# Three up-projections of an MLP's first rows, computed inside the last attention slot

### Which function is being tuned?

```python
x = _L0_xattn_ref(x, ctx_2048, mask, ...)      # 16 heads of 32, context of 361 rows, tanh gate
...
out = out @ cproj_w + cproj_b
hidden = out + residual                        # second attention layer ends here
residual = hidden
y = layer_norm(hidden, ln2_w, ln2_b)
y = jax.nn.gelu(y @ fc_w + fc_b, approximate=True)
y = y @ proj_w + proj_b
return residual + y
```

### Which lines change?

Up-projections 0, 1 and 2 of the first group become work items "U" of slot 31, at head steps 9 to 14. Their sums are copied by VectorE from PSUM to the memory that held the context (`ctx_in`, now owned by the part that both blocks share), and gelu reads them there. The statistics of the rows move from steps 12 to 15 of slot 30 to steps 7 to 10, the scaling from steps 1 and 2 of slot 31 to 14 and 15 of slot 30, and the four turns from steps 3, 6, 9 and 12 of slot 31 to two at step 3 and two at step 5, in two banks. The rows are loaded ahead of the weight pieces. The split of pieces 2 and 3 moves from the head of the MLP block to steps 4 and 5 of slot 32. In the MLP block the first group starts with up-projection 3 and then goes on with the down-projections; up-projection 4 comes just ahead of down-projection 3, as before.

```diff
@@ -70,10 +70,12 @@
-FIRST_SPLIT_AT = {(NS - 2, 9): 0, (NS - 2, 10): 1}
-FIRST_STATS_AT, FIRST_AGGR_AT = {(NS - 2, 12): 0, (NS - 2, 13): 1, (NS - 2, 14): 2, (NS - 2, 15): 3}, (NS - 1, 0)
-FIRST_SCALE_AT = {(NS - 1, 1): (0, 1), (NS - 1, 2): (2, 3)}
-FIRST_T_AT = {3: 0, 6: 1, 9: 2, 12: 3}
+FIRST_SPLIT_AT = {(NS - 2, 11): 0, (NS - 2, 12): 1, (NS, 4): 2, (NS, 5): 3}
+FIRST_STATS_AT, FIRST_AGGR_AT = {(NS - 2, 7): 0, (NS - 2, 8): 1, (NS - 2, 9): 2, (NS - 2, 10): 3}, (NS - 2, 11)
+FIRST_SCALE_AT = {(NS - 2, 14): (0, 1), (NS - 2, 15): (2, 3)}
+FIRST_T_AT = {3: (0, 1), 5: (2, 3)}
+EARLY = 3
+LAST_WORK = WORK[:5] + (("U", 0, 0, {9: 4, 10: 8}), ("U", 1, 0, {11: 6, 12: 6}), ("U", 2, 0, {13: 6, 14: 6}), WORK[8])
 PARTS = 3
@@ -131,7 +133,7 @@
-    return FIRST_WORK if s.at == -1 else WORK
+    return FIRST_WORK if s.at == -1 else LAST_WORK if s.at == NS - 1 else WORK
@@ -191,7 +193,7 @@
-        ctx_any = sb("ctx_in", [128, KT * D])
+        ctx_any = mlp_start.ctx_any
         ctx_in = ctx_any[0:KR, :].rearrange("p (k d) -> p k d", k=KT)
@@ -225,6 +227,10 @@
         mixed = ps("mixed", [128, 512])
+
+        def first_bank(c):
+
+            return side if c % 2 == 0 else work[:, 1, :]
@@ -385,12 +391,12 @@
+                    sp.wait_ge(x_stored, 16 * (B + MG))
+                    mlp_start.load_rows(sp, hidden, 0)
                     for i in (0, 1):
...
                         sp.dma_start(dst[:, :], src).then_inc(mlp_start.consts_in, 16)
-                    sp.wait_ge(x_stored, 16 * (B + MG))
-                    mlp_start.load_rows(sp, hidden, 0)
@@ -501,11 +507,12 @@
                     if s.at == NS - 1 and h in FIRST_T_AT:
-                        if FIRST_T_AT[h] == 0:
-                            act.wait_ge(k_made, G * NS)
-                            act.wait_ge(v_made, KT * NS)
-                            act.wait_ge(mlp_start.consts_in, 16 * 4)
-                        mlp_start.turned_to_hi(act, side, 0, FIRST_T_AT[h])
+                        for c in FIRST_T_AT[h]:
+                            if c == 0:
+                                act.wait_ge(k_made, G * NS)
+                                act.wait_ge(v_made, KT * NS)
+                                act.wait_ge(mlp_start.consts_in, 16 * 4)
+                            mlp_start.turned_to_hi(act, first_bank(c), 0, c)
                     for c in chunks_at(n, h):
@@ -535,8 +542,12 @@
                     if (s.at, h) in FIRST_SPLIT_AT:
-                        act.wait_ge(q_made, NS)
-                        mlp_start.split_hi(act, FIRST_SPLIT_AT[s.at, h], w_hi["q"], w_stage)
+                        i = FIRST_SPLIT_AT[s.at, h]
+                        if i // 2 == 0:
+                            act.wait_ge(q_made, NS)
+                        else:
+                            act.wait_ge(v_made, KT * NS)
+                        mlp_start.split_hi(act, i, w_hi[WN[i // 2]], w_stage)
                     if (s.at, h) in SPLIT_AT:
@@ -586,7 +597,8 @@
                     if s.at == NS - 1 and h - 1 in FIRST_T_AT:
-                        mlp_start.turned_to_32(dve, side, 0, FIRST_T_AT[h - 1])
+                        for c in FIRST_T_AT[h - 1]:
+                            mlp_start.turned_to_32(dve, first_bank(c), 0, c)
                     for c in chunks_at(n, h - 1):
@@ -614,6 +626,9 @@
                                 dve.tensor_tensor(q32[:, :], work[0:T, bank, :], q_bias[:, :], ALU.add).then_inc(q_done, 1)
+                        if kind == "U":
+                            dve.wait_ge(mlp_start.early_made, k + 1)
+                            dve.tensor_copy(mlp_start.early[:, k, :], work[:, bank, 0:MG * T]).then_inc(mlp_start.early_kept, 1)
                         if kind == "O":
@@ -663,7 +678,8 @@
                     if (s.at, h - 1) in FIRST_SPLIT_AT:
-                        mlp_start.split_lo(dve, FIRST_SPLIT_AT[s.at, h - 1], w_hi["q"], w_lo["q"], w_stage)
+                        i = FIRST_SPLIT_AT[s.at, h - 1]
+                        mlp_start.split_lo(dve, i, w_hi[WN[i // 2]], w_lo[WN[i // 2]], w_stage)
                     if (s.at, h) in FIRST_STATS_AT:
@@ -696,6 +712,9 @@
                     y = s.step(ahead)
+                    if kind == "U":
+                        pe.wait_ge(mlp_start.early_kept, k + 1)
+                        return
                     if y.real:
@@ -706,6 +725,23 @@
                 if not y.real or h not in steps:
+                    return
+                if kind == "U":
+                    if h == min(steps):
+                        if k < 2:
+                            pe.wait_ge(mlp_start.y32_done, C)
+                        bank_free(s, i)
+                        pe.wait_ge(mlp_start.w_lo_done, 2)
+                    f = slice(k * 128, (k + 1) * 128)
+                    pairs = [(w_hi["q"][:, c, f], w_lo["q"][:, c, f], mlp_start.turned_hi[:, c, :], mlp_start.turned_lo[:, c, :]) for c in range(C)]
+
+                    def rows_ready(c):
+                        pe.wait_ge(mlp_start.yT_done, c + 1)
+
+                    first = sum(count for step, count in steps.items() if step < h)
+                    last = pieces(work[:, work_bank(s, i), 0:MG * T], pairs, first, first + steps[h], rows_ready if k == 0 else None)
+                    if h == max(steps):
+                        last.then_inc(mlp_start.early_made, 1)
                     return
@@ -767,13 +803,15 @@
                         last.then_inc(xT_made, 1)
-                    if s.at == NS - 1 and h in FIRST_T_AT:
-
-                        if FIRST_T_AT[h] == 0:
+                    for c in FIRST_T_AT.get(h, ()) if s.at == NS - 1 else ():
+
+                        if c == 0:
                             pe.wait_ge(qT_done, NS)
+                        elif c == 1:
+                            pe.wait_ge(kT_done, G * NS)
                         else:
-                            pe.wait_ge(mlp_start.y32_done, FIRST_T_AT[h])
-                        mlp_start.turn(pe, side, 0, FIRST_T_AT[h])
+                            pe.wait_ge(mlp_start.y32_done, c - 1)
+                        mlp_start.turn(pe, first_bank(c), 0, c)
                     for c in chunks_at(n, h) if n.layer == 0 else ():
@@ -828,6 +866,8 @@
         self.turned32 = sb("turned32", [128, 2, MG * T])
+        self.ctx_any = sb("ctx_in", [128, KT * D])
+        self.early = self.ctx_any[:, 0:EARLY * MG * T].rearrange("p (k n) -> p k n", k=EARLY)
         self.x_out = sb("x_out", [T, D])
@@ -836,6 +876,7 @@
         self.w_in = [sem(f"mlp_w_in{i}") for i in range(4)]
+        self.early_made, self.early_kept = sem("early_made"), sem("early_kept")
         self.w_hi_done, self.w_lo_done = sem("mlp_w_hi_done"), sem("mlp_w_lo_done")
@@ -1024,9 +1065,13 @@
                 for k in range(FC):
-                    act.wait_ge(up_made, FC * g + k + 1)
+                    if first(g) and k < EARLY:
+                        act.wait_ge(m.early_kept, k + 1)
+                    else:
+                        act.wait_ge(up_made, FC * g + k + 1 - EARLY)
                     at_least(act, h_done, FC * g + k - 1)
-                    act.activation(h32[:, k % 2, :], up[:, k % 2, 0:N], ACT.Gelu_apprx_tanh, bias=m.f_bias[:, k:k + 1]).then_inc(gelu_done, 1)
+                    src = m.early[:, k, :] if first(g) and k < EARLY else up[:, k % 2, 0:N]
+                    act.activation(h32[:, k % 2, :], src, ACT.Gelu_apprx_tanh, bias=m.f_bias[:, k:k + 1]).then_inc(gelu_done, 1)
                     act.wait_ge(gelu_done, FC * g + k + 1)
@@ -1035,15 +1080,13 @@
                         if c == 0:
-                            act.wait_ge(up_made, FC * (g + 1))
+                            act.wait_ge(up_made, FC * (g + 1) - EARLY)
                         m.turned_to_hi(act, turned[:, c % 2, :], g + 1, c)
...
-            for i in (2, 3):
-                m.split_hi(act, i, w_hi[i // 2], stages)
             groups(act, body)
@@ -1080,8 +1123,6 @@
-            for i in (2, 3):
-                m.split_lo(dve, i, w_hi[i // 2], w_lo[i // 2], stages)
             groups(dve, body)
@@ -1093,7 +1134,7 @@
                 for i, (w, v) in enumerate(todo):
-                    if k == 0 and i % 3 == 0:
+                    if k == (EARLY if first(g) else 0) and i % 3 == 0:
                         pe.wait_ge(m.yT_done, C * g + i // 3 + 1)
@@ -1124,8 +1165,10 @@
             def body(g, more=False):
+                if first(g):
+                    project_up(g, EARLY)
                 for k in range(FC + 1):
-                    if k < FC:
+                    if k < FC and not (first(g) and k <= EARLY):
                         project_up(g, k)
```

### What did one profiled run look like?

The page is one execution under the profiler, slowest core; times in us unless marked ns, Lnnn a source line. Parts: engine busy times, 40 slices in busy tenths (PEclk is TensorE's granted clock), DMA queues, the critical chain, the costliest instruction groups (busy, mean ns, idle before and its releaser), DMA issues. The chain is left out here.

```text
span 1446.1 us, 32506 instructions
## 1 busy us (share of the span) xinstructions
PE 1400.7 (97%) x10624; PEld 1222.3 (85%) x10624; DVE 906.7 (63%) x2844; ACT 882.2 (61%) x2219; POOL 255.3 (18%) x291
## 2 busy tenths in 40 slices
PE   4899999999999999999999999999998899999998
PEld 3788888888888888788888888888887699999997
DVE  4677777777777777787777677777777554232311
ACT  4677777777776777676666666667666553232322
POOL 2222222222222222122212111111111101010100
PEclk9999999999999999999999999999999799999999
DMA  7877777777777778777777777778778250202010
GB/s 177 151 127 120 117 119 125 123 122 123 123 126 123 124 140 181 152 119 122 138 132 133 126 118 125 126 127 127 128 145 145 76 162 14 57 6 62 1 45 23
DMA packets 113630, 163.77 MB, mean 113 GB/s; under 512 B 14686, under 2 KB 86366, under 8 KB 113566
## 3 DMA queue, kind: packets, MB, share of 16 engines
q1 hardware_dynamic: 113566, 162.93, 63.2%
HBM read 62.23 MB, written 9.83 MB: 50 GB/s over the span
## 5 line engine op out<-in xcount | busy, mean ns | idle before, releaser
L474 ACT ACTIVATE p<-p,p_min 100x361 f32<-100x361 f32 x512 | 306.5, 599 | 200.1 <-DVE p_min L582 196.5
L582 DVE CUSTOM_DVE_ANT_0 p<-scores,mask_add 100x361 f32<-100x361 f32 x512 | 264.9, 517 | 9.1 <-PE scores L747 9.0
L801 PEld LDWEIGHTS turned<-ident,p 100*121 100x121 f32 x1536 | 224.2, 186 | 44.0 <-issue 13.8
L532 ACT COPY pT<-turned 121x300 f32<-121x300 f32 x512 | 208.4, 407 | 83.2 <-PE turned L801 82.0
L801 PE MATMUL turned<-ident,p 100*121 100x100 f32 x1536 | 252.7, 274 | 5.9 <-DVE p L642 5.1
L560 DVE RECIPROCAL p_rec<-p_sum 100x1 f32<-100x1 f32 x512 | 82.1, 160 | 261.1 <-PE scores L747 242.0
L642 DVE TENSOR_SCALAR p<-p,p_rec 100x361 f32<-100x361 f32 x512 | 241.7, 472 | 0.3
L747 PE MATMUL scores<-k_st,q_st 96*100 96x362 f32 x512 | 200.3, 391 | 3.1 <-DMA q_st<-qT_hi 2.4
L688 PE MATMUL work<-turned_hi,wk_hi 128*128 128x362 f32 x512 | 170.1, 332 | 1.3 <-POOL turned_lo L415 1.3
L688 PE MATMUL work<-turned_lo,wk_hi 128*128 128x362 f32 x512 | 169.5, 331 | 0.0
L688 PE MATMUL work<-turned_hi,wk_lo 128*128 128x362 f32 x512 | 168.5, 329 | 0.0
(11 more groups left out here) (167 smaller groups left out, 2788.8 us busy)
## 6 DMA issues: line engine op xcount, KB each, us to landing
k_st<-kT_hi SPq DMA_DIRECT2D x256, 181.0 KB, 5.9
k_st<-kT_lo SPq DMA_DIRECT2D x128, 181.0 KB, 7.1
q_st<-qT_hi SPq DMA_DIRECT2D x64, 200.0 KB, 5.3
ctx_in<-in_ctx SPq DMA_DIRECT2D x16, 726.0 KB
ctx_in<-in_ctxT SPq DMA_DIRECT2D x16, 726.0 KB
q_st<-qT_lo SPq DMA_DIRECT2D x32, 200.0 KB, 5.1
hidden<-x_out SPq DMA_DIRECT2D x32, 200.0 KB
stage<-in_fc_w SPq DMA_DIRECT2D x8, 512.0 KB, 6.8
```

The source lines that it names most:

```text
L474: act.activation(p[:, h % 4, 0:S], p[:, h % 4, 0:S], ACT.Exp, bias=p_min[:, h % 4:h % 4 + 1], scale=-1.0, accum_out=p_sum[:, h % 4:h % 4 + ...
L532: act.copy(pT[:, g % 2, :, j, :], turned[0:KR, hh % 2, 0:KT * T].rearrange("p (k t) -> p k t", k=KT)).then_inc(pT_done, 1)
L582: dve.tensor_tensor_reduce(out=p[:, h % 4, 0:S], in0=scores[0:T, h % 2, 0:S], in1=mask_add[:, s.odd, :], scale=-SCALE, scalar=BIG, op0=ALU ...
L801: last = pe.transpose(turned[0:KR, hh % 2, k * T:(k + 1) * T], p[:, hh % 4, k * KR:(k + 1) * KR], ident[0:T, 0:T])
```

### How long did it take before?

| what | value |
|---|---|
| time, median of 3 runs | 1449.27 us |
| time of the profiled execution | 1447.84 us |
| its span in the profile | 1446.1 us |
| TensorE busy, over the span | 1400.7 us (97%) |
| VectorE busy, over the span | 906.7 us (63%) |
| ScalarE busy, over the span | 882.2 us (61%) |
| TensorE busy in 1110 to 1120 / 1120 to 1130 / 1130 to 1140 / 1140 to 1150 us | 6.32 / 8.62 / 7.11 / 8.00 us of 10 |
| granted TensorE clock in the same four stretches | 0.83 / 0.80 / 0.50 / 0.85 |
| TensorE busy and clock, 1170 to 1200 us (MLP) | 30.00 us of 30, 1.00 |

### What was expected?

TensorE bounds the MLP, a chain between TensorE, VectorE and ScalarE the last slot's second half. The MLP's head gains about 4 us, the slot comes out even: -4 to -4.5 us, 1445.0 us, range 1441 to 1448.5.

### Faster or slower?

The edit hardly moved the run time (-0.31%).

The changed kernel takes 1445.28 us (median of 22 runs, 1442.97 to 1450.16) against 1449.41 us before (22 runs): a ratio of 0.9969 with a 95% interval of 0.996 to 0.9977, that is 3.3 to 5.8 us less. Timed a second time it took 1445.04 us, 0.996 (0.9945 to 0.9974). Its profiled execution took 1444.91 us, with a span of 1443.0 us.

A forecast was written before the change was run, and what follows sets the result against it.

The forecast's parts named there:

- MLP bound by TensorE at full clock: In the MLP at the kernel's end, TensorE is busy without a gap at full clock; no size of its own.
- 6.6 us leave the head: MLP's head: three up-projections leave it, about 6.6 us in all at the dense spacing of 0.18 us a matmul.
- Some 2.5 us are lost again: MLP's head: gelu 2 waits behind the split of pieces 4 and 5; some 2.5 us lost, about 4 us gained.
- the predicted hold: MLP block: down-projection 2 comes about 9.9 us after entry, behind gelu 2; TensorE would be there at about 7.7.
- the table load that delays gelu 0: MLP block's entry: a table load of 1.28 us before the first gelu, counted in TensorE's time.
- The last slot comes out even: Last slot: +1.5 us in steps 9 to 15 against about 1.5 us given back by the clock; no net change.
- Steps 9 to 15 of slot 31 were to grow by 1.5 us: Last slot, steps 9 to 15: 36 matmuls plus own work need about 11.2 us of TensorE instead of 9.8, so +1.5.
- The clock was to give back about 1.5: Last slot: the clock stays up through the dense steps, giving back about 1.5 us in mixing, turns and last O.
- The longer bubble at the paired turns: Last slot, steps 3 and 5: two turns at once lengthen the bubble by about 0.5 us.
- the row scaling: Last slot, steps 1 and 2: VectorE loses the row scaling there, about -0.5 us.

### Why was the prediction right, and where it was right by chance?

The time came as forecast, 4.5 us less by the ratio against 4 to 4.5, but the sum was put together from the wrong parts, and that they add up to nearly the same is luck. The forecast had the whole gain come from three up-projections that leave the MLP's head (-4 to -4.5 us), and a last slot that comes out even. In the traces the head gained 2.5 us and the last slot 1.0, slot 30 lost 0.6, and the rest gained 0.2: 3.1 us in all from slot 30 on.

**The main cause.** Most of the gain comes from the work that was moved to make the up-projections possible, the rows' scaling and turns and the split of two weight pieces, not from the up-projections. With all of the change but those three, the kernel took 1447.07 us (0.9975 of the time before, 0.9963 to 0.9988) and in a second timing 1446.69 us (0.997, 0.9953 to 0.9986); with them 0.9969 (0.996 to 0.9977) and, in that second timing, 1445.04 us (0.996, 0.9945 to 0.9974; the kernel before had 1450.77). The intervals overlap, so the timing alone doesn't say what the three are worth. In the traces, of 3.1 us from slot 30 to the end, 2.3 are there without them. These 2.3 are: the last slot, up to VectorE's write of the last hidden rows, 1.9 us shorter (of slot 31, steps 0 to 5, where VectorE no longer scales rows, 8.67 to 9.01 us instead of 9.76; steps 9 to 15, without two of the turns, 8.1 to 8.3 instead of 9.6 to 9.8; from step 15 on 0.4 longer), the MLP's head, from that write to up-projection 4, 0.9 shorter, 0.1 in the rest, less 0.6 in slot 30. The 0.9 is the splits': with them alone put into slot 32 the head took 17.12 us instead of 18.00, and the time did not change measurably (1.0003, 0.9993 to 1.0014). The share of rows and turns is what is left; they were not run alone, so how it divides between them is not shown. The three up-projections themselves net 0.8 us: they cost 3.1 in steps 9 to 15 (11.3 us against 8.1 to 8.3 without them), give back 2.3 from step 15 to the last rows, where the clock stays up, and take 1.6 off the head.

**"MLP bound by TensorE at full clock": right.** From up-projection 4 to the end the traces have 283.5 to 284.0 us before and 283.5 to 283.6 after.

**"6.6 us leave the head": right, as the most that can be had.** With both of the waits that held the head taken away (up-projections 3 and 4 not waiting for a gelu, and pieces 4 to 7 split one gelu later), up-projection 4 came 11.36 us after the last rows, 5.7 us earlier than without the three up-projections (17.1), and TensorE still stood 0.69 us for gelu 0. Against the kernel before (18.00) it is 6.64 us, but 0.9 of these are the splits' of pieces 2 and 3; that this comes near 6.6 is chance.

**"Some 2.5 us are lost again, because gelu 2 stands behind the split of pieces 4 and 5, and the head gains about 4 us": the step that failed.** The head gained 2.5 us, 0.9 of them the splits', so 1.6 for 6.6 us of matmuls: 5.0 us were lost, not 2.5. What held it was another wait, which the diff left in place: up-projection k waits until gelu k - 2 has read the bank that they share. Gelu 1 now reads another memory, but up-projection 3 still waited for it: 4.62 us idle at the block's entry (1.74 before), and then twelve matmuls 0.33 us apart instead of 0.18, at a granted clock of 0.50. With that wait taken away, the stretch from the last rows to up-projection 4 took 13.87 us instead of 15.49, and the predicted hold appeared, 2.25 us of idle TensorE ahead of down-projection 2. With the split moved instead and the wait kept, it took 15.42: nothing gained. The forecast hold was real, but stood second in line, in the shadow of one that was not looked for.

Of the table load that delays gelu 0, the forecast took 1.28 us from the trace; the trace after has it again, at the block's entry. The Trainium skill, in "ScalarE: Activation LUTs", section "What ACT_TABLE_LOAD costs", gives about 1283 ns for the load, and the trace agrees; it adds a drain of about 1380 ns for a change of set, and no such pause stands between load and gelu here (1145.53 + 1.28, and the gelu at 1146.82). Nor does one stand ahead of the load in the kernel before, where the casts end at 1148.38 and the load starts at 1148.40. The Trainium skill and the trace differ there, and by the trace the change of set costs 1.28 us.

**"The last slot comes out even": near, with two of its terms about right, one that did not show and one missing.** Steps 9 to 15 of slot 31 were to grow by 1.5 us: 9.8 to 11.3, or 1.6 against the three traces' mean; but that is 3.1 for the up-projections, less 1.5 that the same steps gain without two of the turns, which the forecast did not count. The clock was to give back about 1.5 in the mixing, the turns and the last O: from step 15 to the last rows it took 10.7 us instead of 12.1 to 13.2; granted was 1.00 from 1128 to 1132 us, where the same kernel without the early matmuls had 0.50. Little of it came in the last O: its first eight matmuls still began 0.43 us apart, and from the first to the last of the twelve it took 4.2 us, against 3.9, 4.2 and 4.8 in the three traces before. The longer bubble at the paired turns, put at 0.5 against 0.5 for the row scaling, did not show: steps 0 to 5 gained 0.9 us and steps 5 to 9 lost 0.1. The missing term is slot 30: the statistics at step 7 wait 2.04 us for rows that have not landed, and slot 30 takes 34.1 instead of 33.5 us in every trace that has them there. The Trainium skill, in "PSUM — Partial Sum Buffer", section "Engine vs sequencer instructions", calls the queues of ScalarE, VectorE and GpSimd strict FIFO; this is what the trace shows, VectorE's next work standing behind the wait.

**What stays open.** The traces account for 3.1 us from slot 30 on, the timing says 3.3 to 5.8. Ahead of slot 30 both programs do the same work. From a head step 46 to 49 us after the start to step 0 of slot 30 it takes 1021.7 to 1022.5 us in four of the five traces of the two kernels, and 1024.7 in the fifth, one of the kernel before: there two head steps near 600 us took 3.72 and 3.68 us instead of 2.60 and 2.16, with a granted clock of 0.83 (1.00 in the first trace) from 600 to 610 us. Whether the rest of the timed gain is chance of this kind was not settled.

### What carries over to other kernels?

When work moves out of a stage, go through the waits of what is now first in that stage: a wait that guarded a buffer against its last reader may guard nothing any more, and costs the most exactly where a stage was shortened. Holds stand one behind the other; taking away the first here brought up a second (2.25 us) and taking away both a third, which gave back 4.6 us. And run the preparation alone: a change that moves a result also moves what leads up to it, and here that was worth more than the move itself (2.3 us against 0.8 in the traces).

### What did the hardware show that was not expected?

The same work can meet the clock's fall at different moments. In the changed slot, steps 5 to 9 took 10.94 to 10.97 us in four traces and 12.35 in a fifth, though TensorE had stood for the same 1.48 us ahead of it in the fifth and in the first: in the fifth the turn behind the idle time already ran at half clock, and full speed came back at about 1121.7 us, in the first at 1118.7. A timed gain of one or two microseconds drowns in this; the stretches of the traces with no such moment in them repeat better (slot 30 within 0.1 us, the MLP's head within 0.1).

The first turn behind that idle time, in the timeline of PE of the changed kernel and then of the one without the wait for a gelu:

```profile
1115.10 0.56 PE L839 MATMUL turned<-ident,p 100*121 100x100 f32 x3 [1.48 <-DVE p L657]
```

```profile
1115.51 0.93 PE L839 MATMUL turned<-ident,p 100*121 100x100 f32 x3 [1.48 <-DVE p L657]
```

The three turns take 0.56 us in the one and 0.93 in the other.
